# A cap on GpSimd's indirect DMAs in flight, in a two-layer block with two mixtures of experts

**Profiler page.** One profiled execution on the slowest core, in us unless ns is written; L12 is line 12 of the kernel. 1 busy time (PEld: TensorE's weight loads), 2 busy tenths in 40 slices (PEclk: granted clock), 3 DMA queues, 4 the chain that ended last, 5 costly groups with the idle time before them and its releaser, 6 DMA issues. The chain is left out here.

```text
span 466.3 us, 8859 instructions
## 1 busy us (share of the span) xinstructions
PE 383.1 (82%) x2582; PEld 352.3 (76%) x2582; DVE 323.7 (69%) x1169; ACT 258.8 (55%) x505; POOL 273.7 (59%) x324
## 2 busy tenths in 40 slices
PE   0695986967059999995999999878979989599994
PEld 0583875856059999994899999767868888598873
DVE  6879787766947666670127786773699989796553
ACT  2233224411026676673477676538868887589883
POOL 5926777777777777741777777507777777000000
PEclk9999997997559999997899999959989999799999
DMA  6899994111434666634577675311222222000001
GB/s 185 267 362 312 289 393 146 48 51 51 140 92 157 216 214 229 210 131 161 163 213 233 209 213 166 121 63 51 64 67 65 72 65 64 11 13 23 13 12 35
DMA packets 45902, 65.17 MB, mean 140 GB/s; under 512 B 8585, under 2 KB 23330, under 8 KB 45858
## 3 DMA queue, kind: packets, MB, share of 16 engines
q1 hardware_dynamic: 37666, 47.83, 31.7%
q0 software_dynamic: 8192, 16.79, 12.2%
HBM read 28.93 MB, written 35.65 MB: 138 GB/s over the span
## 5 line engine op out<-in xcount | busy, mean ns | idle before, releaser
L549 POOL DMA_INDIRECT slot_rows<-xn_tok,slot_of x128 | 129.2, 1010 | 49.7 <-issue 38.7
L563 POOL DMA_INDIRECT onehot<-expert_rows,slot_of x64 | 61.4, 959 | 46.7 <-DMA expert_rows<-zeros 27.8
L563 POOL DMA_INDIRECT route_tmp<-expert_rows,slot_of x64 | 62.0, 969 | 19.5 <-issue 19.5
L1407 DVE TENSOR_TENSOR act<-sg,ps 128x384 f32<-128x384 f32 x48 | 26.6, 553 | 57.2 <-ACT sg L1011 56.8
L739 PE MATMUL ps<-w_dn,actT 96*128 x384 | 53.2, 283 | 2.2 <-ACT zeros L1020 2.2
L739 PEld LDWEIGHTS ps<-w_dn,actT 96*128 96x128 f32 x384 | 48.4, 198 | 2.9 <-issue 2.9
L1011 ACT ACTIVATE sg<-ps 128x384 f32<-128x384 f32 x48 | 23.6, 491 | 38.2 <-PE ps L748 38.2
L825 PE MATMUL ps<-prT,rows 128*128 128x128 f32 x256 | 34.5, 291 | 8.8 <-DVE raw_fc L1553 8.8
L825 PEld LDWEIGHTS ps<-prT,rows 128*128 128x128 f32 x256 | 32.1, 203 | 11.7 <-issue 11.5
L748 PE MATMUL ps<-w_gu,raw_fc 128*128 x192 | 38.2, 345 | 0.7 <-ACT raw_fc L1005 0.6
L1020 ACT COPY zeros<-ps 128x512 f32<-128x512 f32 x48 | 28.1, 586 | 18.7 <-PE ps L739 18.7
(11 more groups left out here) (241 smaller groups left out, 904.1 us busy)
## 6 DMA issues: line engine op xcount, KB each, us to landing
slot_rows<-zeros SPq DMA_DIRECT2D x12, 1024.0 KB, 12.1
rows<-slot_rows SPq DMA_DIRECT2D x48, 256.0 KB
expert_rows<-zeros SPq DMA_DIRECT2D x48, 256.0 KB
x_tok<-in_L_attn_x_dram SPq DMA_DIRECT2D x8, 256.0 KB, 5.3
slot_rows<-xn_tok,slot_of POOLq DMA_INDIRECT x128
out_dram<-raw_fc SPq DMA_DIRECT2D x16, 128.0 KB, 1.9
w_dn<-in_L_ffn_w_down_dram SPq DMA_DIRECT2D x1, 1536.0 KB, 16.6
onehot<-expert_rows,slot_of POOLq DMA_INDIRECT x64
```

The lines of the kernel that those rows point to most:

```text
L549: g.indirect_dma_start(out=slot_rows[r], out_offset=bass.IndirectOffsetOnAxis(ap=slot_of[:, n:n + 1], axis=0), in_=xn_tok[:, r * HT + t, : ...
L563: g.indirect_dma_start(out=gath[b % 4][:, j, :], out_offset=None, in_=expert_rows[r], in_offset=bass.IndirectOffsetOnAxis(ap=slot_of[:, n: ...
L1407: v.tensor_tensor(act[u][:].rearrange("p (a b) i -> p a b i", a=2), sg[u][:].rearrange("p (a b) i -> p a b i", a=2), ps[:, 1 + 2 * u:3 + 2 ...
```

**Starting point.**

| | before |
|---|---|
| median of 3 runs | 471.0 us (469.08 to 472.22) |
| profiled execution: its time, its span | 468.12 us, 466.3 us |
| TensorE busy | 383.1 us (82%) |
| VectorE busy | 323.7 us (69%) |
| ScalarE busy | 258.8 us (55%) |
| GpSimd busy | 273.7 us (59%) |
| mean granted TensorE clock | 0.925 |

**Reference program.**

```python
xn = layernorm(x)
s = causal_conv(xn, phazor, ...)              # a linear recurrence over each sequence
# 32 experts, 4 of them per token
logits = xn @ router_w
topk_w, topk_idx = top_k(softmax(logits), 4); topk_w /= sum(topk_w)
routed = sum over the 4 chosen e of topk_w[e] * ((silu(xn @ w_gate[e]) * (xn @ w_up[e])) @ w_down[e])
sh = (silu(xn @ sh_gate) * (xn @ sh_up)) @ sh_down * sigmoid(xn @ sh_gate_w)
x = x + s * silu(routed + sh)
# second layer: attention within a sequence, gated by 8 dense-computed experts, 2 per token
xn = layernorm(x)
s = attention(xn, wq, bq, wk, bk, wv, bv)
x = x + s * silu(moe8(xn, w_gate, w_fc, w_proj))
```

**Modification.** Each half has two semaphores for its scatters in place of one, and the scatters take them in turn. Before it issues a scatter, GpSimd waits until the one two places ahead of it has landed. Whoever waited for all of a half's scatters now waits for both semaphores. Before it issues the eight gathers of a sequence, GpSimd waits until the eight of the sequence ahead have landed. Order, sizes, addresses and buffers are as they were.

```diff
+FLIGHT = 2
...
-        sent = [sem(f"sent{r}") for r in range(NH)]
+        sent = [[sem(f"sent{r}_{u}") for u in range(FLIGHT)] for r in range(NH)]
...
-                sp.wait_ge(sent[r], 16 * HT * TOP0)
+                for u in range(FLIGHT):
+                    sp.wait_ge(sent[r][u], 16 * HT * TOP0 // FLIGHT)
...
                     for k in range(TOP0):
                         n = (r * HT + t) * TOP0 + k
+
+                        nth, u = (n - r * HT * TOP0) // FLIGHT, n % FLIGHT
+                        if nth:
+                            pool.wait_ge(sent[r][u], 16 * nth)
                         g.indirect_dma_start(
                             out=slot_rows[r], out_offset=bass.IndirectOffsetOnAxis(ap=slot_of[:, n:n + 1], axis=0),
-                            in_=xn_tok[:, r * HT + t, :], in_offset=None).then_inc(sent[r], 16)
+                            in_=xn_tok[:, r * HT + t, :], in_offset=None).then_inc(sent[r][u], 16)
...
                 if b >= 4:
                     pool.wait_ge(c_f, b - 3)
+                if b:
+
+                    pool.wait_ge(g_in[(b - 1) % 4], 16 * 2 * TOP0 * ((b - 1) // 4 + 1))
                 for j in range(2 * TOP0):
```

More of the change, by code:

```diff
@@ L1080, in _ @@
                 if q == 0 and step == 0:
-                    sc.wait_ge(sent[0], 16 * HT * TOP0)
+                    for u in range(FLIGHT):
+                        sc.wait_ge(sent[0][u], 16 * HT * TOP0 // FLIGHT)
                 if q and step == 1:
@@ L1092, in _ @@
                 stage_e(n, turn, after)
-            sc.wait_ge(sent[1], 16 * HT * TOP0)
+            for u in range(FLIGHT):
+                sc.wait_ge(sent[1][u], 16 * HT * TOP0 // FLIGHT)
             def tanh_f(p):
```

**Effect.**

| | before | after |
|---|---|---|
| median | 469.8 us (10 runs, 467.8 to 472.2) | 521.7 us (10 runs, 518.9 to 523.5) |
| profiled execution: its time, its span | 468.12 us, 466.3 us | 517.96 us, 516.2 us |
| GpSimd busy | 273.7 us (59%) | 274.9 us (53%) |
| TensorE busy | 383.1 us (82%) | 390.0 us (76%) |
| mean granted TensorE clock | 0.925 | 0.883 |

A forecast was written before the change was run, and what follows sets the result against it. TensorE and VectorE were taken to carry the path, reached by GpSimd's DMAs at each half's first row load and the sums over gathered rows. 471 + 6 (scatters) + 9 + 2 (gathers) = 488 us, 8 times in 10 between 475 and 505.

The forecast's parts named there:

- the scatters': Scatters capped at two in flight: 6 us reach the path in the first half, nothing more in the second.
- the gathers': Waits between sequences' gathers: nearly all of 9 us reaches the path in the first half, 2 to 3 us more in the second.
- The step that failed: Second half's 64 scatters: end near 207 us, row load goes at 217.50, so some 10 us of slack and nothing more lost.
- In quiet traffic two in flight are free: Scatters in quiet traffic: landed 2.25 us after start, two issues take 2.55 us, so the new wait is met already.
- the lag of the first half: Scatters beside fills and weights before 70 us: 5 us landing, period 2.5 us, about 13 scatters in the time of 25, some 14 us.
- The slack: Ahead of the first transpose of expert rows, at 133.42 us: about 7.5 us, so 6 us of the lag come through.
- The sum: Whole kernel: 471 + 6 + 9 + 2 = 488 us, with gathers landing in 2.5 us and a sequence taking 11.3 us, not 10.05.

**Why the prediction had the direction right and the size too small.**

The kernel got 52 us slower, 521.7 us in place of 469.8. The forecast was 488 us, slower, with an upper bound of 505. Of the 34 us that it missed, 21 are the scatters' (6 put, 27.1 measured with their cap alone) and 12 the gathers' (11 put, 23.6 measured with their wait alone). The main cause of the measured outcome: GpSimd now waits for landings that take longer than the issues between, first at the scatters (the scatter cap alone costs 27.1 us), then between the sequences' gathers (their wait alone costs 23.6 us). With four scatters in flight in place of two, or with the gathers waiting two sequences back in place of one, the same semaphores cost nothing measurable (1.0026, interval 0.9992 to 1.0059; and 1.0013, interval 0.9951 to 1.0075).

The step that failed: "In the second half 64 more scatters end near 207 [...]; that slack of some 10 us also moves with the first half, so nothing more." It took the pace of the uncapped kernel, 1.3 us a scatter, for the capped one. The prediction had asked what a landing takes in quiet traffic, and what it takes beside the fills, but not what it takes beside the first half's experts, when the DMA engines are a little over half busy (0.55). There the 64 scatters took 102 us in place of 83. The row load that waits for them went 29.4 us late, where 6 us were expected, and TensorE, VectorE and ScalarE stood idle for 16 us. With the cap on the second half alone those scatters took 106 us, so they are slow without a late start; and the slack that was to cover this had been spent on the first half's lag. That is why the cap on the second half alone costs 6.1 us and the cap on both 27.1. The prediction also took the row load for the only thing that hangs on the second half's last scatter. GpSimd issues the first half's gathers behind it, in order: they started 26.0 us late, and VectorE waited 9.37 us for those of the eighth sequence, so the end of the changed kernel hangs on them.

Point by point:

- In quiet traffic two in flight are free. As forecast: between 81 and 91 us the capped scatters follow each other every 1.28 us.
- Beside the fills a landing was put at 5 us, the lag of the first half at 14 us, and 6 us of it on the path. The 5 us was an estimate with no landing read beside the fills; it was near (median 5.4 us), but the lag was 21.1 us: single landings were longer (one idle time was 6.26 us), and the pace was that of the late ones, 3.0 us a scatter up to 74 us. The slack was as forecast (7.7 us, 7.5 put), so 13.4 us reached TensorE. The landings between 37 and 75 us, and those from 75 to 120 us, in the changed kernel:

```profile
slot_rows<-xn_tok,slot_of POOLq DMA_INDIRECT x13, 5.4
```

```profile
slot_rows<-xn_tok,slot_of POOLq DMA_INDIRECT x35, 2.2
```

- The gathers: the prediction had GpSimd wait for a sequence's last landing before it issues the next sequence's first gather, and that mechanism was right. The term was too small. It took 2.5 us from a last gather's start to the next first one; the trace has 3.22 us, since GpSimd starts 0.65 us behind VectorE on the same landing (368.73 and 368.08), and 2.8 to 4.4 us beside the second half's experts. From sequence to sequence it took 12.0 to 12.5 us in most of the calm pass, where 11.3 were put, and 11.6 to 13.3 in the busy one. So the first pass took 16.8 us longer, not 9 (17.4 us with the gathers' wait alone), and the rest 7.1, not 2 to 3.
- The sum took the 2.5 us as read from the one moment at which VectorE happened to wait, in calm traffic, and used it everywhere.

The Trainium skill, in "DMA: Bandwidth & Descriptors", section "Anatomy of one DMA — SWDGE (gpsimd) path", puts a DMA issued from GpSimd at 2.0 us fixed and the bytes at 436 GB/s; an estimate from that page for 64 KB is 2.15 us. The trace agrees in quiet traffic, with 2.2 us. The same page, section "Latency and other measured facts", puts the access to device memory at 0.2 us on average and 2 us at high load. The trace agrees in the direction, and shows more: beside the fills the median landing is 3.2 us longer (5.4 us and 2.2 us), and how much of that is the memory and how much a queue ahead of the packets it does not tell.

What stays open: with the loads and stores of the first half cut to an eighth, only half of the second half's loss came back (the 64 scatters took 94 us, against 105 with the cap and 83 without). Cutting the row loads alone to a quarter moved that stretch by 1 us. So the stores' traffic is the likelier part of it, but the stores were not cut alone. The other half is, by the trace of the run with both cut, for the most part six single waits (7.5 us together), each behind a 16 KB packet of the instruction queue that held one of the 16 DMA engines for 1.1 to 1.4 us; no run left these packets out, so this is a reading and not shown by experiment.

**What to carry to other kernels.**

A cap on transfers in flight is free only where the time to land, in the traffic of that stage, is less than the issues that the cap allows; take that time from every stage in which the capped transfers run, not from a quiet one, and by its late ones, not its median. Where landings vary, try a greater depth: here four scatters in flight in place of two cost nothing measurable. Follow every consumer of the capped stream, also what the same engine issues behind it: here the gathers behind the scatters set the end, and not only the row load that waits for them. Slack is spent once: two delays ahead of the same wait need it together.

**What the runs showed of the hardware.**

- GpSimd resumes later than VectorE on the same landing: 0.65 or 0.66 us in four sequences of the second pass where both waited (368.73 and 368.08, 380.91 and 380.26, 393.12 and 392.46, 405.17 and 404.51 us), and 0.79 us at most in this trace (320.25 and 319.46). It is no fixed cost of GpSimd's: with loads and stores cut, it started scatters 0.27 us after the landing that they waited for.
- A semaphore wait of GpSimd that is already met shows no cost: the capped scatters run at 1.28 us between 81 and 91 us, the uncapped ones at 1.27 to 1.28 us.
- The scatter of 64 KB lands after 2.2 us in quiet traffic and after 5.4 us (median) with the DMA engines full.
- With the first half's loads and stores cut to an eighth, a 16 KB packet of the instruction queue took 1.1 to 1.4 us on one of the 16 DMA engines, and a scatter beside each of the six landed after 3.3 to 4.2 us in place of 2.2.
